# Cross-attention and low-rank feed-forward: inputs on one queue in their order of use, warm-ups at the start, and softmax steps on two units at once

## What was changed

All inputs go through the queue of SyncE, in a new order, and x and Wq stand behind the keys' inputs. The warm-ups stand first on TensorE instead of last, and are 11 instead of 9. Key maxima, query maxima, subtractions, exponentials, sums and inverses of queries each take both units of a pair in one instruction of 128 x 1024; the query buffers are two of twice the size instead of three. Four query units instead of eight are shifted by a matmul; twelve instead of eight are subtracted from on VectorE. The four lists of steps are in a new order. A scratch tile of v_sum is changed, and two waits are added for it and for GpSimd. Key exponentials stay single (they carry a bias of their own for each unit).

```diff
 TENSOR_ORDER = ordered("""
-    k_logit0 q_logit0 k_turn0 q_shift0 k_logit1 q_shift1 k_turn1 q_logit1 k_turn2 k_logit2 q_shift2 q_shift3 k_turn3
...
-    ffn_half6 ffn_half7 warm_up0
+    warm_up0 k_logit0 k_turn0 k_logit1 k_turn1 q_logit0 vo_product0 k_turn2 k_logit2 q_shift0 q_shift1 k_turn3
+    q_logit1 k_turn4 k_logit3 q_shift2 q_shift3 k_turn5 q_logit2 q_turn0 k_turn6 k_logit4 q_turn1 k_turn7 q_logit3
...
 SCALAR_ORDER = ordered("""
-    wq_high0 wk_high0 x_high0 c_high0 wk_high1 k_exponent0 k_exponent1 k_copy0 q_exponent0 q_exponent1 k_copy1
...
+    c_high0 wk_high0 wk_high1 wq_high0 k_exponent0 k_exponent1 x_high0 k_copy0 k_copy1 k_exponent2 k_exponent3
+    c_high1 k_copy2 q_exponent0 k_copy3 k_exponent4 k_exponent5 x_high1 k_copy4 q_exponent1 k_copy5 k_exponent6
...
 VECTOR_ORDER = ordered("""
-    x_stats0 x_moments0 x_centre0 x_variance0 wq_low0 wk_low0 x_low0 c_low0 wk_low1 k_maximum0 k_maximum1 q_maximum0
...
+    wk_low0 c_low0 wk_low1 x_stats0 k_maximum0 x_moments0 x_variance0 x_centre0 wq_low0 x_low0 k_maximum1 x_stats1
+    q_maximum0 x_moments1 vo_scale0 x_centre1 x_variance1 k_maximum2 q_total0 singular0 q_maximum1 q_inverse0
+    singular1 vo_scale1 k_maximum3 q_total1 q_maximum2 q_inverse1 k_inverse0 q_subtract2 k_maximum4 x_low1
...
-WARM_UPS = 9
-
-SHIFTED = 8
+WARM_UPS = 11
+
+SHIFTED = 4
...
-        ps_kl = [bank("ps_kl0"), bank("ps_kl1")]
+        ps_kl2 = es.enter_context(nc.psum_tensor("ps_kl", [P, 2, BANK], F32))
+        ps_kl = [ps_kl2[:, 0, :], ps_kl2[:, 1, :]]
         ps_kt = bank("ps_kt")
-        ps_q = [bank("ps_q0"), bank("ps_q1")]
+        ps_q2 = es.enter_context(nc.psum_tensor("ps_q", [P, 2, BANK], F32))
+        ps_q = [ps_q2[:, 0, :], ps_q2[:, 1, :]]
...
-        neg_max_f = [sb(f"neg_max_f{i}", [P, HEADS]) for i in range(2)]
-        neg_max_q = [sb(f"neg_max_q{i}", [P, HEADS], F32R) for i in range(2)]
-        eq = [sb(f"eq{i}", [P, HEADS, DH]) for i in range(3)]
+        neg_max_f = [sb(f"neg_max_f{i}", [P, 2, HEADS]) for i in range(2)]
+        neg_max_q = [sb(f"neg_max_q{i}", [P, 2, HEADS], F32R) for i in range(2)]
+        eq = [sb(f"eq{i}", [P, 2, HEADS, DH]) for i in range(2)]
...
             sp.dma_start(wk_sb[:, WK_PARTS[0]], wk[:, WK_PARTS[0]]).then_inc(wk_in[0], 16)
             sp.dma_start(c_in[:, 0, :], ctx[:, 0, :]).then_inc(c_landed[0], 16)
             sp.dma_start(wk_sb[:, WK_PARTS[1]], wk[:, WK_PARTS[1]]).then_inc(wk_in[1], 16)
+            sp.dma_start(x_pair[:, 0, :], x_nat[:, 0, :]).then_inc(x_landed[0], 16)
+            sp.dma_start(wq_sb[:], wq).then_inc(wq_in, 16)
             sp.dma_start(vo_sb[:], vo_w).then_inc(vo_in, 16)
+            sp.dma_start(cols_sb[:], cols).then_inc(cols_in, 16)
             sp.dma_start(ctxT[:], ctx_t).then_inc(ctxT_in, 16)
             sp.dma_start(c_in[:, 1, :], ctx[:, 1, :]).then_inc(c_landed[1], 16)
             sp.dma_start(x_pair[:, 1, :], x_nat[:, 1, :]).then_inc(x_landed[1], 16)
-            sp.dma_start(cols_sb[:], cols).then_inc(cols_in, 16)
+            sp.dma_start(r4_sb[:], r4).then_inc(r4_in, 16)
             sp.dma_start(v_sb[:], v_t).then_inc(v_in, 16)
-            sp.dma_start(r4_sb[:], r4).then_inc(r4_in, 16)
             sp.dma_start(u_sb[:], u_t).then_inc(u_in, 16)
...
-            def q_exponent(v):
-                if v < SHIFTED:
-                    act.wait_ge(q_shifted, v + 1)
-                    wait(act, q_norm, v - 2)
-                    act.activation(eq[v % 3][:], heads(ps_q[v % 2][:]), ACT.Exp).then_inc(q_exp, 1)
+            def q_exponent(u):
+                if 2 * u < SHIFTED:
+                    act.wait_ge(q_shifted, 2 * u + 2)
+                    wait(act, q_norm, 2 * u - 2)
+                    act.activation(eq[u % 2][:], both_heads(ps_q2[:]), ACT.Exp).then_inc(q_exp, 2)
                 else:
-                    act.wait_ge(q_less, v + 1 - SHIFTED)
-                    act.activation(eq[v % 3][:], eq[v % 3][:], ACT.Exp).then_inc(q_exp, 1)
+                    act.wait_ge(q_less, 2 * u + 2 - SHIFTED)
+                    act.activation(eq[u % 2][:], eq[u % 2][:], ACT.Exp).then_inc(q_exp, 2)
...
-            act.dma_start(x_pair[:, 0, :], x_nat[:, 0, :]).then_inc(x_landed[0], 16)
-            act.dma_start(wq_sb[:], wq).then_inc(wq_in, 16)
...
-            def k_maximum(k):
-                dve.wait_ge(k_logits, k + 1)
-                dve.tensor_reduce(neg_max_k[:, k:k + 1], ps_kl[k % 2][:], AX.X, ALU.max, negate=True).then_inc(k_max, 1)
+            def k_maximum(u):
+                dve.wait_ge(k_logits, 2 * u + 2)
+                dve.tensor_reduce(neg_max_k[:, 2 * u:2 * u + 2], ps_kl2[:], AX.X, ALU.max, negate=True).then_inc(k_max, 2)
...
-            def q_maximum(v):
-                dve.wait_ge(q_logits, v + 1)
-                if v < SHIFTED:
-                    wait(dve, q_shifted, v - 1)
-                    maxima = neg_max_q[v % 2]
+            def q_maximum(u):
+                dve.wait_ge(q_logits, 2 * u + 2)
+                if 2 * u < SHIFTED:
+                    wait(dve, q_shifted, 2 * u - 2)
+                    maxima = neg_max_q[u % 2]
                 else:
-                    maxima = neg_max_f[v % 2]
-                dve.tensor_reduce(maxima[:], heads(ps_q[v % 2][:]), AX.X, ALU.max, negate=True).then_inc(q_max, 1)
-
-            def q_subtract(v):
-
-                dve.wait_ge(q_max, v + 1)
-                wait(dve, q_norm, v - 2)
-                dve.tensor_tensor(eq[v % 3][:], heads(ps_q[v % 2][:]), neg_max_f[v % 2][:].unsqueeze(2).to_broadcast([P, HEADS, DH]),
-                                  ALU.add).then_inc(q_less, 1)
+                    maxima = neg_max_f[u % 2]
+                dve.tensor_reduce(maxima[:], both_heads(ps_q2[:]), AX.X, ALU.max, negate=True).then_inc(q_max, 2)
+
+            def q_subtract(u):
+
+                dve.wait_ge(q_max, 2 * u + 2)
+                wait(dve, q_norm, 2 * u - 2)
+                dve.tensor_tensor(eq[u % 2][:], both_heads(ps_q2[:]), neg_max_f[u % 2][:].unsqueeze(3).to_broadcast([P, 2, HEADS, DH]),
+                                  ALU.add).then_inc(q_less, 2)
...
-            def q_total(v):
-                dve.wait_ge(q_exp, v + 1)
-                dve.tensor_reduce(sum_q[:, v, :], eq[v % 3][:], AX.X, ALU.add).then_inc(q_sum, 1)
-
-            def q_inverse(v):
-                dve.wait_ge(q_sum, v + 1)
-                dve.reciprocal(rec_q[:, v, :], sum_q[:, v, :]).then_inc(q_rec, 1)
+            def q_total(u):
+                dve.wait_ge(q_exp, 2 * u + 2)
+                dve.tensor_reduce(sum_q[:, 2 * u:2 * u + 2, :], eq[u % 2][:], AX.X, ALU.add).then_inc(q_sum, 2)
+
+            def q_inverse(u):
+                dve.wait_ge(q_sum, 2 * u + 2)
+                dve.reciprocal(rec_q[:, 2 * u:2 * u + 2, :], sum_q[:, 2 * u:2 * u + 2, :]).then_inc(q_rec, 2)
```

More of the change, by code:

```diff
@@ L68 @@
-    ffn_half6 ffn_half7 warm_up0
+    warm_up0 k_logit0 k_turn0 k_logit1 k_turn1 q_logit0 vo_product0 k_turn2 k_logit2 q_shift0 q_shift1 k_turn3
+    q_logit1 k_turn4 k_logit3 q_shift2 q_shift3 k_turn5 q_logit2 q_turn0 k_turn6 k_logit4 q_turn1 k_turn7 q_logit3
+    m_product0 m_product1 q_turn2 k_turn8 k_logit5 q_logit4 q_turn3 k_turn9 m_product2 m_product3 q_turn4 k_turn10
+    k_logit6 q_turn5 k_turn11 q_logit5 g_product0 q_turn6 k_turn12 k_logit7 q_turn7 k_turn13 q_logit6 o_all0 o_all1
+    o_all2 k_turn14 q_turn8 o_all3 k_turn15 rank_left0 q_logit7 m_product4 m_product5 m_product6 m_product7
@@ new lines @@
+    w_product0 w_product1 w_product2 square_sum0 w_product3 w_product4 q_turn9 g_product1 norm_rows0 w_product5
+    w_product6 q_turn10 w_product7 w_product8 q_turn11 w_product9 x1_turn0 q_turn12 w_product10 w_product11 q_turn13
+    o_part1 o_part2 q_turn14 w_product12 w_product13 q_turn15 square_sum1 w_product14 w_product15 square_sum2
+    o_part3 norm_rows1 norm_rows2 ffn_all0 square_sum3 ffn_all1 x1_turn1 ffn_all2 norm_rows3 ffn_all3 x1_turn2
+    ffn_half0 ffn_half1 x1_turn3 ffn_half2 ffn_half3 ffn_half4 ffn_half5 ffn_half6 ffn_half7
@@ new lines @@
+    c_high1 k_copy2 q_exponent0 k_copy3 k_exponent4 k_exponent5 x_high1 k_copy4 q_exponent1 k_copy5 k_exponent6
+    k_exponent7 q_copy0 k_copy6 v_sum0 v_sum1 k_copy7 v_sum2 q_copy1 k_exponent8 k_exponent9 q_exponent2 v_sum3
+    q_copy2 k_copy8 q_exponent3 q_copy3 k_exponent10 k_copy9 k_exponent11 q_copy4 k_copy10 m_copy0 q_exponent4
+    k_copy11 q_copy5 k_exponent12 k_exponent13 q_copy6 k_copy12 u_high0 q_copy7 rank_sum0 k_copy13 k_exponent14
+    k_exponent15 u_high1 k_copy14 v_high0 k_copy15 v_high1 v_high2 v_high3 q_copy8 o_bias0 u_high2 u_high3 o_square0
@@ L80 @@
+    q_exponent5 q_exponent6 m_copy1 w_high0 q_copy9 q_copy10 q_copy11 q_exponent7 x1_high0 q_copy12 q_copy13
+    q_copy14 o_square1 o_bias1 o_bias2 o_square2 w_high2 q_copy15 w_high3 o_bias3 o_square3 x1_high1 x1_high2
+    x1_high3
 """)
 VECTOR_ORDER = ordered("""
-    x_stats0 x_moments0 x_centre0 x_variance0 wq_low0 wk_low0 x_low0 c_low0 wk_low1 k_maximum0 k_maximum1 q_maximum0
```

(37 more changed lines are left out.)

## The program it belongs to

```python
# x, ctx: (32, 64, 512); Wq, Wk, Wv: (512, 64); Wo: (64, 512); per batch element:
h = _layernorm(x)
qh = einsum('bcn,oc->bon', h, Wq).reshape(b, 8, 64, 512)
kh = einsum('bcn,oc->bon', ctx, Wk).reshape(b, 8, 64, 512)
vh = einsum('bcn,oc->bon', ctx, Wv).reshape(b, 8, 64, 512)
qh = softmax(qh, axis=-2) * SCALE        # over the 64 features of a head
kh = softmax(kh, axis=-1)                # over the 512 positions
context = einsum('bhdn,bhen->bhde', kh, vh)
out = einsum('bhde,bhdn->bhen', context, qh).reshape(b, 512, -1)
out = einsum('bcn,oc->bon', out, Wo) + bo
x = x + out / max(norm over c, 1e-12) * g * sqrt(64)
W_eff = U_top*relu(S_top*alpha+beta) @ Vh_top + U_tail*S_tail @ Vh_tail \
        + U_tail_r*S_tail_r*relu(D) @ R @ Vh_tail_r          # (512, 512)
x = x + _layernorm(x) @ W_eff.T + bias
```

## Where the time went without the edit

| what | value |
|---|---|
| time before, median of 2 runs | 96.86 us (96.82 to 96.89) |
| profiled execution, its own time | 95.79 us |
| its span, slowest core (all: 90.6 to 94.3) | 94.3 us |
| granted TensorE clock, every core | 1.000 |
| busy TensorE / VectorE / ScalarE / GpSimd | 79.8 / 65.5 / 56.0 / 48.5 us |
| idle of TensorE ahead of its first product | 10.9 us |
| other idle of TensorE by releaser, largest | 1.1 us for exponentials, 0.8 us for U_lo |

### One profiled run, no edit

How to read it: one execution, slowest core, us unless ns; L and a number is a source line. 1 busy time by engine, 2 the same in 40 slices (tenths; PEclk the granted TensorE clock), 3 DMA queues, 4 the chain that set the end, 5 groups by cost and what they waited for, 6 DMA issues and landing times.

```text
span 94.3 us, 2019 instructions; the slowest of 8 cores (90.6 to 94.3 us)
## 1 busy us (share of the span) xinstructions
PE 79.8 (85%) x546; PEld 54.7 (58%) x546; DVE 65.5 (70%) x144; ACT 56.0 (59%) x124; POOL 48.5 (52%) x54
## 2 busy tenths in 40 slices
PE   0000398979899989999999999699999999999996
PEld 0000256547477653755844534578788777887894
DVE  3140975479989999699999799904997850057770
ACT  1402727397999899999799699171343546452000
POOL 4420000046616924599849899667762099425440
DMA  0899999831000000000000000000000000000015
GB/s 9 178 153 307 362 421 293 229 103 74 10 7 0 0 0 0 0 0 10 0 0 0 3 3 0 7 0 0 0 0 0 7 0 0 0 0 0 0 46 187
DMA packets 2387, 5.68 MB, mean 60 GB/s; under 512 B 388, under 2 KB 900, under 8 KB 2120
## 3 DMA queue, kind: packets, MB, share of 16 engines
q1 hardware_dynamic: 2088, 5.02, 17.5%
q10 hardware_dynamic: 288, 0.52, 2.3%
HBM read 5.02 MB, written 0.52 MB: 59 GB/s over the span
## 4 chain that ended last, share of the span: by engine, by line
PE 68%; DVE 10%; DMA 8%; issue 6%; ACT 5%; SPq 1%; DVEq 0%; ACTq 0%
PE ps_kl L613 12%; PE ps_kl L468 8%; DMA wk_sb<-wk 8%; PE ps_kt L478 7%; PE ps_qt L537 7%; PE ps_o L543 4%; PE ps_m L492 4%; PE ps_q L521 4%; PE ps_kl L621 4%; PE ps_q L621 3%; DVE U_lo L906 2%; DVE neg_max_k L835 2%; PE ps_kt L668 2%; PE ps_q L530 2%; PE ps_m L503 2%
## 5 line engine op out<-in xcount | busy, mean ns | idle before, releaser
L367 POOL TENSOR_TENSOR qn<-eq,rec_q 128x512 f32<-128x512 f32 x16 | 17.1, 1071 | 29.2 <-DVE rec_q L871 28.5
L727 ACT ACTIVATE qT<-ps_qt 128x512 f32<-128x512 f32 x16 | 9.8, 614 | 7.9 <-PE ps_qt L537 7.9
L468 PE MATMUL ps_kl<-c_hi,WkT_hi 64*128 64x512 f32 x16 | 4.6, 564 | 11.0 <-ACT c_hi L691 10.9
L702 ACT ACTIVATE ek<-ps_kl,neg_max_k 128x512 f32<-128x512 f32 x16 | 11.0, 698 | 3.2 <-DVE neg_max_k L835 3.2
L835 DVE TENSOR_REDUCE neg_max_k<-ps_kl 128x1 f32<-128x512 f32 x16 | 10.3, 677 | 3.5 <-PE ps_kl L468 3.3
L478 PE MATMUL ps_kt<-ident,ek 128*128 128x128 f32 x64 | 10.9, 298 | 1.1 <-ACT ek L702 1.1
L867 DVE TENSOR_REDUCE sum_q<-eq 128x8 f32<-128x512 f32 x16 | 10.5, 674 | 1.8 <-ACT eq L719 0.9
L478 PEld LDWEIGHTS ps_kt<-ident,ek 128*128 128x128 f32 x64 | 7.6, 150 | 6.2 <-issue 6.0
L708 ACT ACTIVATE ekT<-ps_kt 128x512 f32<-128x512 f32 x16 | 9.8, 614 | 2.1 <-PE ps_kt L478 1.9
L537 PE MATMUL ps_qt<-ident,qn 128*128 128x128 f32 x64 | 9.8, 276 | 0.2 <-ACT qT L727 0.2
L537 PEld LDWEIGHTS ps_qt<-ident,qn 128*128 128x128 f32 x64 | 7.4, 140 | 3.0 <-issue 2.3
(11 more groups left out here) (163 smaller groups left out, 189.3 us busy)
## 6 DMA issues: line engine op xcount, KB each, us to landing
v_sb<-v_t SPq DMA_DIRECT2D x1, 1024.0 KB, 11.1
u_sb<-u_t SPq DMA_DIRECT2D x1, 1024.0 KB, 16.6
c_in<-ctx SPq DMA_DIRECT2D x2, 256.0 KB, 8.2
ctxT<-ctx_t SPq DMA_DIRECT2D x1, 512.0 KB, 9.0
r_sb<-r SPq DMA_DIRECT2D x1, 290.6 KB
x_pair<-x_nat ACTq DMA_DIRECT2D x1, 256.0 KB, 3.1
wq_sb<-wq ACTq DMA_DIRECT2D x1, 256.0 KB, 7.2
vo_sb<-vo_w SPq DMA_DIRECT2D x1, 256.0 KB, 7.4
```

What stands on the lines that cost most here:

```text
L367: pool.tensor_tensor(qn[v % 2][:], eq[v % 3][:], rec_q[:, v, :].unsqueeze(2).to_broadcast([P, HEADS, DH]), ALU.mult).then_inc(q_norm, 1)
L468: last = pe.matmul(ps_kl[b][:], w[rows_of(b), at], c[rows_of(b), p, :], start=(w is WkT_hi and c is c_hi), stop=(c is c_lo))
L702: act.activation(ek[k % 4][:], ps_kl[k % 2][:], ACT.Exp, bias=neg_max_k[:, k:k + 1], accum_out=sum_k[:, b // 2, t, b % 2:b % 2 + 1]).then_ ...
L727: act.activation(qT[b][:, :, j * P:(j + 1) * P], ps_qt[:].rearrange("p (t n) -> p t n", t=TILES), ACT.Copy).then_inc(q_sb[0], 1)
```

## Timing with the edit

Change in run time: +3.6%.

The changed kernel took 100.87 us (median of 11 runs, 99.59 to 102.64) against 96.79 us of the kernel before on the same chips (10 runs). The ratio is 1.036, with a 95% interval from 1.030 to 1.042: slower by 3.6%, where 91.5 us was forecast. The ratio leaves out executions that took over 1.5% longer than the fastest of their kernel or in which one die of four cores ran slow, so it is smaller than the quotient of the medians, 1.042. The profiled run (100.64 us) has a span of 99.0 us on its slowest core, against 94.3 before.

What follows compares the result with a forecast made beforehand. It took late inputs up to 10.9 us, then TensorE's work, to bound the kernel. Terms: 4 (start) + 1.5 (clock) + 0.9 (shift matmuls) - 1 (new holes) = 5.4 us less, 91.5 us; range 88.5 to 95.

Steps and rivals of the forecast that it cites:

- The earlier start: First key product: with its 0.5 MB of inputs going first, expected at about 6.5 to 7 us, some 4 us earlier.
- The clock: First products on TensorE: the engine begins at 1.2 GHz; if warm-ups raise it, they save perhaps 1.5 us.
- New waits of TensorE put at 1 us, without a row: TensorE: new holes in its work, put at a loss of 1 us with no profile row behind it.
- the fewer shift matmuls: Query units on TensorE: four shift matmuls fewer were to save about 0.9 us.
- Middle carried whole: TensorE from about 25 us: busy in nearly every slice, so an early start is carried to the end almost whole.
- The rival: Product-maximum-exponentials loop sets the pace: 0.68 us more per key and query pair, 10.9 us, ending about 101; slower: chance 0.06.

## Review

### Why the prediction was wrong

**The main cause.** The change opens two gaps in TensorE's work, 2.6 us after the first product and 2.7 us at 56 us, and with each the engine fell to half speed (granted clock 0.5, that is 1.2 GHz) for some microseconds, on the slowest core for about 10 and 3. With both gaps filled by 29 more matmuls that nobody reads, five as warm-ups and twelve in each gap, and nothing else touched, the changed kernel took 96.2 us instead of 100.9, 0.997 of the kernel before instead of 1.036. So the clock was the whole of the loss against the kernel before: 3.9% or 3.8 us by the ratios, 4.7 us by the medians. It is about half of the 9.4 us by which the forecast of 91.5 us was missed. The other half is the forecast gain, which did not come even with the clock held: with both gaps filled the first product came 2.5 us earlier than in the kernel before (8.4 against 10.9 us), but the large weight product no earlier (61.0 against 60.7 us), so the lead was lost in waits between them.

**The earlier start: right.** I expected the first product at 6.5 to 7 us, some 4 us earlier, since 0.5 MB of inputs would come first. It came at 7.7 us instead of 10.9, 3.2 us earlier; a small miss in size.

**The clock: the step that failed.** I wrote that the warm-ups raise the clock and the first products then save perhaps 1.5 us, and took it as kept. They raised it for the one product that follows them (0.48 us for two matmuls). Then TensorE idled 2.6 us for the first maximum and exponentials, the granted clock fell to 0.5 at 10.9 us, and the products took 0.63 us for two matmuls until past 20 us, against 0.42 at full speed. The kernel before also began at half speed, up to about 18 us, so the warm-ups bought little: they gave a full clock ahead of a gap, and it fell there. The Trainium skill, page "TensorE: Matmul & The Clock Gate", Part 1, says of this clock: "the default state is throttled, and activity releases the throttle." The trace agrees: fast matmuls at 8.0 us, slow ones from 11.7 us after the idle time.

**New waits of TensorE put at 1 us, without a row: mis-sized.** Its waits after the first product grew from 2.6 to 9.1 us, that is by 6.5. One is the 2.6 us already told, one the 2.7 us wait for a subtraction that stood behind three other VectorE steps (1.5, 0.2 and 2.0 us) in the new list, and 2.0 us are for paired exponentials of 1.0 us. With the clock held up and the real work waiting much as before, the kernel was level with the one before. So whatever the early start and the fewer shift matmuls gave, these waits took back; no run prices them one by one.

**Middle carried whole: wrong.** I took it that an early start is carried to the end, as TensorE is busy in nearly every slice. With the start alone and single units the kernel took 97.8 us (1.015 of the kernel before), and with 16 warm-ups and its first gap filled 97.0 us (0.993). In that last run the first product came 2.8 us earlier and the clock was full, and yet the fourth key product stood at 25.7 us as in the kernel before: the lead, and with it the 1.5 us forecast for faster first products, had gone mostly into waits for a copy (1.5 us) and a maximum (1.0 us). A full row of busy digits did not mean that TensorE could have run ahead of VectorE and ScalarE, whose steps it waits for and which were nearly as busy there.

**The rival.** The strongest way to the other side, the longer loop of paired maximum and exponentials, was to give about 101 us. The time came out so by luck, for no fall of the clock stood in that sum. The mechanism holds only in part: the pairs in the old lists gave 111.0 us (with the clock fallen there too, to 0.95 to 0.97), but in the new lists the kernel is level as long as the clock holds. With the late subtraction and one GpSimd scaling moved forward too, and the gaps filled, it took 95.3 us, 0.984 of the kernel before. That gain of 1.6% is the most that any run found in the change, where I had forecast 5.6%.

**Left open.** Which of the 29 matmuls are needed; what the one queue and the new order of the inputs give each by itself; why the first hole is of another length from core to core; and whether single units with a better order of the first steps would keep the early start.

### What to carry to other kernels

In this kernel two gaps of 2.6 and 2.7 us in TensorE cost 3.8 to 4.7 us on top of their own length. So look behind each gap of the busiest engine for the granted clock and for the time of the same matmul before and after it, on every core, since the slowest core sets the time. Judge a repair with the other gaps closed: filling the first alone left the ratio at 1.040, with more warm-ups and both gaps filled it was 0.997, and with two steps moved as well 0.984. Warm-ups were lost here where a gap followed them, and steps on two units at once need lists in which nothing long stands between the maximum and what waits for it.

### What the runs showed of the hardware that I had not expected

- The clock fell differently on the cores of one execution of one program: with the first gap filled and the second open, one core took 93.4 us at a mean granted clock of 1.000 and another 98.8 us at 0.948.
- The granted clock's record does not show the slow beginning. In the kernel before it reads 1.000 on the core whose first product took 1.76 us against 0.91 us of a later one; a fall after full speed does show. The time of a matmul is the surer sign.
- A U_lo step of VectorE took 2.02 us while GpSimd worked on V_lo, and 0.74 us when it ran at 58.67 us, where GpSimd had a small step of 4x512 numbers for the most part. The rows show this coincidence, and no run took it apart:

```profile
55.59 2.02 DVE L905 SCALAR_TENSOR_TENSOR U_lo<-u_sb,cols_sb,U_hi 128x512 fp32r<-128x512 f32 x1
...
58.67 0.74 DVE L905 SCALAR_TENSOR_TENSOR U_lo<-u_sb,cols_sb,U_hi 128x512 fp32r<-128x512 f32 x1
```

```profile
55.80 1.27 POOL L377 TENSOR_TENSOR V_lo<-v_sb,V_hi 128x512 fp32r<-128x512 f32 x1
```
